# Relu results kept in PSUM, gated sums moved to VectorE, and the weights' split moved to a casting DMA and GpSimd, in a transformer block on eight cores

## The chip, the cores and the metric

The kernel runs on all 8 cores of one Trainium2 chip. Each core works on its own sequence (256 rows of 128 numbers) with its own copy of the weights; the cores exchange nothing. The metric is device time in microseconds of the slowest core, the median over runs.

## What is computed

The block is feed-forward, retrieval, feed-forward (a "macaron"), with the same feed-forward weights in both halves:

```
x = x + 0.5 * ffn(layernorm(x))
x = x + retrieval(layernorm(x))        # causal scores * decay**(distance-1), times x, times out_scale
x = x + 0.5 * ffn(layernorm(x))

ffn(x):  x = x + softmax(q k^T * scale) v Wo + bo          # one attention head of width 128
         gates = softmax(x Wg + bg)                        # 8 experts, none is skipped
         h_e   = relu(x W1_e + b1_e)                       # 128 -> 512
         out_e = h_e W2_e + b2_e                           # 512 -> 128
         return x + sum over e of gates_e * out_e
```

All inputs are float32. The large products are made of three products each in the `fp32r` type: an operand `a` is split into a high half (`a` rounded to fp32r) and a low half (`a - high`, also fp32r), and `a*b` is `lo(a)*hi(b) + hi(a)*hi(b) + hi(a)*lo(b)`.

## The kernel before, in words

All data of one core stays in SBUF; tensors are transposed, so that features lie on the partitions and the 256 rows of the sequence in the free dimension. The outer loop runs over two phases, k = 0 and 1, one for each feed-forward half; between them stands the retrieval. There is no scheduler: each engine has its own instruction list, written out in order, and the lists meet at semaphores.

**A phase.** `attention(k)` makes the normalised rows, q, k, scores, the probabilities (`ex`), the context and at last `zhi` and `zlo`, the halves of the feed-forward's input, and `facc`, the accumulator of the output. Then the feed-forward goes in 16 pairs p = 0 to 15, two for each expert e = p // 2; a pair is 256 of the 512 hidden features as two blocks of 128, each 256 rows wide, so one PSUM bank of 512 columns. `G` numbers pairs over both phases.

- **TensorE** (lines 223 to 426) runs `up(p)`, 6 matmuls into bank `up_ps[G % 4]`, and four pairs later (LAG = 4, line 27) `down(p)`, 6 matmuls into columns 0:256 of `down_ps[e % 4]`: up 4, down 0, up 5, down 1 and so on. `fill(n)` are matmuls on zeros. Up(p) may overwrite its bank once the relus of pair p-4 are done (line 287). Down(p) waits for the pair's high half (322) and, at the third matmul, for its low half (329); for e of 4 and over it also waits for the gated read of expert e-4 (315).
- **ScalarE**, `relu` (lines 474 to 483): two activations with the bias b1, from PSUM into the SBUF buffer `hF`, 6 pairs deep. For the pairs 9, 10, 12, 13, 14 (`HI_ON_ACT`, 48) ScalarE also makes the high half, `hi` (485 to 491, a cast of 512 columns), for the last pair in two pieces (`end_hi`, 493). It also does the softmax's exponentials, the copy of the transposed gates (508), and `dpow` after the first phase (539).
- **VectorE** makes the high half of the other ten pairs (`hi`, 636 to 643), the low half of all (`lo`, 654 to 661; `end_lo`, 645), and in pairs 9 to 14 one `gate(e)` each (685 to 696): (down_ps + b2) * gbc into the SBUF buffer `gated`, two deep. `gate` 0 and 4 wait for `gbc_in` (690). `finish` (698) does expert 7 into `end_gated`.
- **GpSimd** adds `gated` to `facc` (`add`, 810 to 824) and makes `rstd` by a power (799), `center` and `dmask`.
- **SyncE** issues all DMAs on one queue, in this order: x, params, identity, attention weights, eight times `wraw[e]` (both matrices of one expert, 512 KB, line 207), `shp` (208). In each phase it waits for `gT_done`, writes the gates to HBM (`gate_rows`, 212), waits for that, and reads them back spread over all partitions into `gbc`, in two halves of 512 KB (216).

**Splitting the weights** is done once, in phase 0, while the feed-forward already runs. The high halves are casts of 512 columns from `wraw`, 11 on ScalarE (lines 430 to 440, called at 461, 518, 519, 532, 534) and 5 on VectorE (554 to 560, called at 601, 611 and 622 to 624). The low halves are 14 subtractions on GpSimd (804 to 808, experts 0 to 6) and two on VectorE (562, called at 784 and 786). Up(p) of a new expert waits for `w1hi` and `w1lo` (283), down(p) for `w2hi` and `w2lo` (310).

## Time and profile before

| | us |
|---|---|
| runs of the kernel before, median of 3 (lowest, highest) | 92.36 (92.27, 92.96) |
| span of the profiled execution, slowest core (core 6) | 90.6 |
| spans of the eight cores | 89.4 to 90.6 |
| first feed-forward, first up matmul to the end of `end_gated` | 18.56 to 50.19 |
| second feed-forward, the same | 63.04 to 87.48 |

The span runs from the first to the last instruction of the core. The timed 92.36 holds the span and 1.76 us around it, before the first and after the last instruction; the profiled execution has no own time besides its span. TensorE is busy for 85% of the span, VectorE for 78%, ScalarE for 57%, GpSimd for 43%. TensorE's granted clock is full but for two short stretches in the first attention and the very end.

### The profile page before, as it was taken

What the parts mean: (1) busy time and instruction counts of PE and PEld (TensorE: products, weight loads), DVE (VectorE), ACT (ScalarE), POOL (GpSimd) and SP (SyncE); (2) the same over time, 40 slices, a digit from 0 to 9 for tenths busy, and PEclk for the clock granted to TensorE, in tenths of its full rate; (3) what the DMA queues carried; (4) which work ended last, traced back from release to release, by engine and by line L of the source; (5) the groups of instructions that cost most, each with busy time, mean ns of one, the idle gap of its engine ahead of it and who ended that gap; (6) DMA issues with size and microseconds to landing.
All of it is one profiled execution on the core that took longest, in us unless ns stands there. A gap on an engine that the chain in (4) does not pass through costs nothing. (4 is left out here: it accounts for less than half of the span.)

```text
span 90.6 us, 1678 instructions; the slowest of 8 cores (89.4 to 90.6 us)
## 1 busy us (share of the span) xinstructions
PE 76.8 (85%) x569; PEld 70.8 (78%) x569; DVE 70.6 (78%) x161; ACT 51.4 (57%) x127; POOL 39.2 (43%) x43
## 2 busy tenths in 40 slices
PE   4938885589557997989988996999999999999980
PEld 4827774479537976979867995889999999999960
DVE  1055689999999999999997795574499999993950
ACT  6008494706993678877930411462497749799200
POOL 1042479899975572044786613000000001776440
PEclk9996699999999999999999999999999999999997
DMA  1789999991000940000000000000000095000001
GB/s 37 90 241 195 338 315 329 335 305 61 7 4 0 264 199 4 0 7 0 0 0 0 0 0 0 0 7 0 0 0 4 0 270 204 0 0 0 0 4 58
DMA packets 2632, 7.42 MB, mean 82 GB/s; under 512 B 432, under 2 KB 832, under 8 KB 2624
## 3 DMA queue, kind: packets, MB, share of 16 engines
q1 hardware_dynamic: 2624, 7.32, 27.1%
q8 instruction: 4, 0.07, 0.3%
q14 instruction: 4, 0.03, 0.1%
HBM read 7.18 MB, written 0.15 MB: 81 GB/s over the span
## 5 line engine op out<-in xcount | busy, mean ns | idle before, releaser
L482 ACT ACTIVATE hF<-up_ps,pcol 128x256 f32<-128x256 f32 x64 | 26.3, 477 | 12.3 <-PE up_ps L295 12.2
L819 POOL TENSOR_TENSOR facc<-facc,gated 128x256 f32<-128x256 f32 x12 | 12.8, 1065 | 30.5 <-DVE gated L694 29.6
L660 DVE TENSOR_TENSOR hlo<-hF,hhi 128x512 fp32r<-128x512 f32 x30 | 24.4, 813 | 1.6 <-ACT hhi L491 0.2
L348 PE MATMUL down_ps<-hlo,w2hi 128*128 128x256 f32 x64 | 19.0, 297 | 4.1 <-DVE hlo L660 3.5
L289 PE MATMUL up_ps<-zhi,w1lo 128*128 128x256 f32 x64 | 18.0, 283 | 1.5 <-DVE zhi L630 1.5
L342 PE MATMUL down_ps<-hhi,w2lo 128*128 128x256 f32 x64 | 18.3, 288 | 0.3 <-DVE gated L694 0.3
L343 PE MATMUL down_ps<-hhi,w2hi 128*128 128x256 f32 x64 | 17.8, 280 | 0.0
L290 PE MATMUL up_ps<-zhi,w1hi 128*128 128x256 f32 x64 | 17.8, 280 | 0.0
L295 PE MATMUL up_ps<-zlo,w1hi 128*128 128x256 f32 x64 | 17.7, 282 | 0.0
L348 PEld LDWEIGHTS down_ps<-hlo,w2hi 128*128 128x128 f32 x64 | 12.0, 188 | 6.1 <-DVE hlo L660 5.4
L289 PEld LDWEIGHTS up_ps<-zhi,w1lo 128*128 128x128 f32 x64 | 12.0, 188 | 1.8 <-DVE zhi L630 1.7
L227 PE MATMUL up_ps<-zeros 128*128 128x256 f32 x63 | 11.7, 329 | 1.2 <-DVE zeros L750 1.2
L342 PEld LDWEIGHTS down_ps<-hhi,w2lo 128*128 128x128 f32 x64 | 12.0, 188 | 0.9 <-issue 0.5
L643 DVE CAST hhi<-hF 128x512 fp32r<-128x512 f32 x20 | 11.6, 579 | 0.9 <-ACT hF L482 0.9
L290 PEld LDWEIGHTS up_ps<-zhi,w1hi 128*128 128x128 f32 x64 | 12.0, 188 | 0.0
L343 PEld LDWEIGHTS down_ps<-hhi,w2hi 128*128 128x128 f32 x64 | 12.0, 188 | 0.0
L806 POOL TENSOR_TENSOR w1lo<-wraw,w1hi 128x512 fp32r<-128x512 f32 x7 | 9.9, 1412 | 4.9 <-DVE w1hi L556 3.5
L295 PEld LDWEIGHTS up_ps<-zlo,w1hi 128*128 128x128 f32 x64 | 11.9, 188 | 0.0
L808 POOL TENSOR_TENSOR w2lo<-wraw,w2hi 128x512 fp32r<-128x512 f32 x7 | 9.8, 1396 | 2.1 <-ACT w2hi L436 1.6
L227 PEld LDWEIGHTS up_ps<-zeros 128*128 128x128 f32 x63 | 9.7, 224 | 1.2 <-DVE zeros L750 1.2
L694 DVE SCALAR_TENSOR_TENSOR gated<-down_ps,pcol,gbc 128x256 f32<-128x256 f32 x14 | 6.6, 475 | 1.2 <-PE down_ps L348 1.2
L491 ACT CAST hhi<-hF 128x512 fp32r<-128x512 f32 x10 | 6.2, 622 | 0.3
(131 smaller groups left out, 106.4 us busy)
## 6 DMA issues: line engine op xcount, KB each, us to landing
wraw<-experts SPq DMA_DIRECT2D x8, 512.0 KB, 10.8
gbc<-gate_rows SPq DMA_DIRECT2D x4, 512.0 KB, 5.2
shp<-decay_shapes SPq DMA_DIRECT2D x1, 384.0 KB, 14.2
wattn<-attn_weights SPq DMA_DIRECT2D x1, 260.0 KB, 4.3
xs<-x_rows SPq DMA_DIRECT2D x1, 128.0 KB, 2.3
out_rows<-xs SPq DMA_DIRECT2D x1, 128.0 KB, 1.7
ident_t<-identity SPq DMA_DIRECT2D x1, 64.0 KB, 3.5
gate_rows<-gT SPq DMA_DIRECT2D x2, 8.0 KB
```

The source lines that it names most:

```text
L227: pe.matmul(up_ps[2][:, 0:SEQ], zeros[:, 0:P], zeros[:, :], start=True, stop=True)
L289: pe.matmul(dst, w1lo[:, e, tile(d)], zhi[:, :], start=True, stop=False)
L290: pe.matmul(dst, w1hi[:, e, tile(d)], zhi[:, :], start=False, stop=False)
L295: last = pe.matmul(up_ps[(NPAIR * k + p) % NU][:, i * SEQ:(i + 1) * SEQ], w1hi[:, e, tile(d)], zlo[:, :], start=False, stop=True)
L342: pe.matmul(dst, w2lo[:, e, tile(d)], hhi[:, G % NH, cols], start=(d == 0), stop=False)
L343: pe.matmul(dst, w2hi[:, e, tile(d)], hhi[:, G % NH, cols], start=False, stop=False)
L348: return pe.matmul(dst, w2hi[:, e, tile(d)], hlo[:, G % NH, i * SEQ:(i + 1) * SEQ], start=False, stop=(d == DQ - 1))
L482: act.activation(hF[:, G % NH, i * SEQ:(i + 1) * SEQ], up_ps[G % NU][:, i * SEQ:(i + 1) * SEQ], ACT.Relu, bias=pcol[:, COL_B1 + n:COL_B1 + ...
L643: dve.tensor_copy(hhi[:, G % NH, :], hF[:, G % NH, :]).then_inc(hi_vec_done, 1)
L660: dve.tensor_tensor(hlo[:, G % NH, :], hF[:, G % NH, :], hhi[:, G % NH, :].bitcast(F32), ALU.subtract).then_inc(lo_done, 1)
L806: pool.tensor_tensor(w1lo[:, e, :], wraw[:, e, 0, :], w1hi[:, e, :].bitcast(F32), ALU.subtract).then_inc(w1lo_done[e], 1)
L819: pool.tensor_tensor(facc[:, :], facc[:, :], gated[:, e % 2, :], ALU.add).then_inc(sum_done, 1)
```

## The change

It does these things at once:

1. `relu` writes its result back into the PSUM bank that it reads (`up_ps`). The buffer `hF` is gone. The high half (a cast) and the low half (a subtraction) read the PSUM bank. Up(p) now waits until the low half of pair p-4 is done (`last_read`) and no longer for its relus alone.
2. All 15 `hi` of a phase are on ScalarE; VectorE has none. `lo` stands in VectorE's list ahead of the gate of the same pair.
3. The gated products go into columns 256:512 of the `down_ps` banks, and `add` moves from GpSimd to VectorE, right behind each `gate`. The gates stand at the pairs 8, 9, 10, 11, 12 and 14. Down(p) of e of 4 and over waits for the sum and no longer for the gated read.
4. The high halves of the weights are not computed by an engine: GpSimd issues a second DMA of each expert from HBM, with a conversion to fp32r (`cast_w_hi`). Casts 0 to 2 are issued early (0 after x has landed, 1 and 2 behind `center`), cast e+3 behind the low halves of expert e. All 16 low halves are on GpSimd, each expert's waiting for both of its DMAs.
5. `dpow` moves on ScalarE into pair 11 of phase 0; `dmask` and the later `rstd` follow at the end of GpSimd's list.

```diff
@@ tensor @@
+            def last_read(G):
+                k, p = G // NPAIR, G % NPAIR
+                if p == NPAIR - 1:
+                    pe.wait_ge(end_lo_done, PAIR * (k + 1))
+                else:
+                    pe.wait_ge(lo_done, G + 1 - k)
...
-                    pe.wait_ge(w1hi_done[e], 1)
+                    pe.wait_ge(whi_in[e], 16)
                     pe.wait_ge(w1lo_done[e], 1)
                 if G >= NU and i == 0:
-                    pe.wait_ge(relu_done, PAIR * (G - NU + 1))
+                    last_read(G - NU)
...
-                        pe.wait_ge(gate_done, (NE - 1) * k + e - 3)
+                        pe.wait_ge(sum_done, (NE - 2) * k + e - 3)
...
-                    pe.wait_ge(*hi_of(k, p))
+                    pe.wait_ge(hi_done, G + 1 - k)
@@ scalar @@
-                    act.activation(hF[:, G % NH, i * SEQ:(i + 1) * SEQ], up_ps[G % NU][:, i * SEQ:(i + 1) * SEQ], ACT.Relu,
-                                   bias=pcol[:, COL_B1 + n:COL_B1 + n + 1]).then_inc(relu_done, 1)
+                    h = up_ps[G % NU][:, i * SEQ:(i + 1) * SEQ]
+                    act.activation(h, h, ACT.Relu, bias=pcol[:, COL_B1 + n:COL_B1 + n + 1]).then_inc(relu_done, 1)
...
-                act.copy(hhi[:, G % NH, :], hF[:, G % NH, :]).then_inc(hi_act_done, 1)
+                act.copy(hhi[:, G % NH, :], up_ps[G % NU][:, :]).then_inc(hi_done, 1)
...
-                    if p in HI_ON_ACT:
+                    if p < NPAIR - 1:
                         hi(k, p)
@@ vector @@
-                dve.tensor_tensor(hlo[:, G % NH, :], hF[:, G % NH, :], hhi[:, G % NH, :].bitcast(F32), ALU.subtract
+                dve.tensor_tensor(hlo[:, G % NH, :], up_ps[G % NU][:, :], hhi[:, G % NH, :].bitcast(F32), ALU.subtract
...
+            def add(k, e):
+                dve.wait_ge(gate_done, (NE - 1) * k + e + 1)
...
+                if e < NE - 2:
+                    dve.tensor_tensor(facc[:, :], gated[e % 4], facc[:, :], ALU.add).then_inc(sum_done, 1)
...
+                    if p < NPAIR - 1:
+                        lo(k, p)
                     for e in range(NE - 2):
                         if p == GATE_AT[e]:
                             gate(k, e)
-                    if p < NPAIR - 1:
-                        lo(k, p)
+                            add(k, e)
...
-                end_lo(k, 0)
+                for i in range(PAIR):
+                    end_lo(k, i)
                 gate(k, NE - 2)
-                end_lo(k, 1)
+                add(k, NE - 2)
@@ gpsimd @@
+            def cast_w_hi(e):
+                pool.dma_start(whi[:, e, :, :], experts[:, e, :, :]).then_inc(whi_in[e], 16)
...
+            pool.wait_ge(x_in, 16)
+            cast_w_hi(0)
...
-            for e in range(NE - 1):
+            for e in range(1, EARLY_CASTS):
+                cast_w_hi(e)
+            for e in range(NE):
                 split_w_lo(e)
...
+                if e + EARLY_CASTS < NE:
+                    cast_w_hi(e + EARLY_CASTS)
+                if e == EARLY_CASTS:
...
                     pool.tensor_tensor(facc[:, :], facc[:, :], x2T[:, :], ALU.add).then_inc(x2T_added, 1)
```

## Rows read from the trace of the kernel before

**Rows 1.** the page's head

```profile
span 90.6 us, 1678 instructions; the slowest of 8 cores (89.4 to 90.6 us)
```

**Rows 2.** windows of both feed-forwards: PE, PEld, DVE, ACT, POOL busy, PEclk, DMA share, GB/s

```profile
18.56:50.20 31.64, 27.30 (x204) 24.78 (x205) 30.53 (x49) 20.53 (x48) 20.67 (x19) 1.00 0.17 57
...
63.04:87.50 24.46, 24.40 (x203) 23.92 (x204) 20.28 (x45) 16.67 (x41) 7.41 (x8) 1.00 0.14 45
```

**Rows 3.** waits in the first feed-forward (us in total, times, longest)

```profile
PE down_ps L348 <- DVE hlo L660: 3.5, 6, 1.2
```

**Rows 4.** timeline of VectorE and GpSimd, first feed-forward: start, us, instruction

```profile
25.53 1.64 DVE L660 TENSOR_TENSOR hlo<-hF,hhi 128x512 fp32r<-128x512 f32 x1
...
36.62 0.69 DVE L660 TENSOR_TENSOR hlo<-hF,hhi 128x512 fp32r<-128x512 f32 x1
...
43.98 0.47 DVE L694 SCALAR_TENSOR_TENSOR gated<-down_ps,pcol,gbc 128x256 f32<-128x256 f32 x1
44.38 0.83 DVE L660 TENSOR_TENSOR hlo<-hF,hhi 128x512 fp32r<-128x512 f32 x1
...
25.09 1.54 POOL L806 TENSOR_TENSOR w1lo<-wraw,w1hi 128x512 fp32r<-128x512 f32 x1
...
43.54 4.55 POOL L819 TENSOR_TENSOR facc<-facc,gated 128x256 f32<-128x256 f32 x4 [0.76 <-DVE gated L694]
```

**Rows 5.** timeline of ScalarE, second feed-forward

```profile
64.64 0.84 ACT L482 ACTIVATE hF<-up_ps,pcol 128x256 f32<-128x256 f32 x2 [2.84 <-PE up_ps L295]
...
68.85 0.36 ACT L508 COPY gT<-down_ps 8x256 f32<-8x256 f32 x1 [0.35 <-PE down_ps L359]
...
80.16 0.84 ACT L482 ACTIVATE hF<-up_ps,pcol 128x256 f32<-128x256 f32 x2
81.03 0.62 ACT L491 CAST hhi<-hF 128x512 fp32r<-128x512 f32 x1
...
82.99 0.84 ACT L482 ACTIVATE hF<-up_ps,pcol 128x256 f32<-128x256 f32 x2
```

**Rows 6.** waits in the second feed-forward

```profile
ACT hF L482 <- PE up_ps L295: 5.5, 6, 2.8
```

**Rows 7.** ScalarE's groups: the same width read from PSUM and from SBUF

```profile
L500 ACT CAST hhi<-hF 128x256 fp32r<-128x256 f32 x4 | 1.4, 408 | 0.0
...
L451 ACT ACTIVATE x2T<-down_ps 128x256 f32<-128x256 f32 x1 | 0.4, 366 | 0.0
```

**Rows 8.** VectorE's timeline at the end of both feed-forwards

```profile
49.58 0.61 DVE L703 SCALAR_TENSOR_TENSOR end_gated<-down_ps,pcol,gbc 128x128 f32<-128x128 f32 x2 [0.48 <-PE down_ps L348]
...
86.87 0.61 DVE L703 SCALAR_TENSOR_TENSOR end_gated<-down_ps,pcol,gbc 128x128 f32<-128x128 f32 x2 [0.48 <-PE down_ps L348]
```

**Rows 9.** VectorE's timeline at the end of both attentions, and the chain

```profile
9.89 0.43 DVE L556 CAST w1hi<-wraw 128x512 fp32r<-128x512 f32 x1 [1.18 <-DMA wraw<-experts]
...
13.78 1.17 DVE L620 TENSOR_SCALAR ex<-ex,rsum 128x256 f32<-128x256 f32 x1
14.87 1.49 DVE L556 CAST w1hi<-wraw 128x512 fp32r<-128x512 f32 x1
...
18.03 0.28 DVE L630 TENSOR_TENSOR zhi<-up_ps,ub 128x128 fp32r<-128x128 f32 x1
...
60.55 0.35 DVE L620 TENSOR_SCALAR ex<-ex,rsum 128x256 f32<-128x256 f32 x1
```

**Rows 10.** DMA: the queue's timeline, landings, and the rate

```profile
7.83 0.71 SPq L208 DMA_DIRECT2D shp<-decay_shapes  x1
...
DMA to landing us min/median/max: 14.2/14.2/14.2
...
DMA to landing us min/median/max: 4.7/5.2/5.8
...
9.00:12.00 3.00, 2.74 (x18) 2.44 (x18) 2.11 (x5) 1.74 (x5) 1.27 (x1) 0.69 1.01 324
```

**Rows 11.** GpSimd's subtractions of the weights (min/median/max, ns)

```profile
L806 POOL TENSOR_TENSOR w1lo<-wraw,w1hi x7: 1269/1392/1556, 10.4 to 30.1; 128x512 fp32r<-128x512 f32 x7
```

More of the change, by code:

```diff
@@ L139, in macaron @@
         side = down_ps[2:]
+        gated = [b[:, SEQ:2 * SEQ] for b in down_ps]
         uT_ps = (up_ps[0][:, 0:P], down_ps[0][:, 0:P])
@@ L154, in macaron @@
         zeros_set, mhalf_set = sem("zeros_set"), sem("mhalf_set")
-        w1hi_done, w2hi_done, w1lo_done, w2lo_done = (
-            [sem(f"{n}_done{e}") for e in range(NE)] for n in ("w1hi", "w2hi", "w1lo", "w2lo"))
+        whi_in = [sem(f"whi_in{e}") for e in range(NE)]
+        w1lo_done, w2lo_done = ([sem(f"{n}_done{e}") for e in range(NE)] for n in ("w1lo", "w2lo"))
         wvo_ready, wvo_done, bvo_done, bqs_done = (
@@ L188, in macaron @@
         block = ctx.enter_context(nc.Block())
-        def hi_of(k, p):
-            on_act = p in HI_ON_ACT
-            by_act = sum(j <= p for j in HI_ON_ACT)
-            count = k * len(HI_ON_ACT) + by_act if on_act else k * (NPAIR - 1 - len(HI_ON_ACT)) + p + 1 - by_act
-            return (hi_act_done if on_act else hi_vec_done), count
         def tile(t):
@@ L429, in _ @@
         def _(act):
-            def split_w1_hi(e):
-                act.wait_ge(w_in[e], 16)
-                act.copy(w1hi[:, e, :], wraw[:, e, 0, :]).then_inc(w1hi_done[e], 1)
-            def split_w2_hi(e):
-                act.wait_ge(w_in[e], 16)
-                act.copy(w2hi[:, e, :], wraw[:, e, 1, :]).then_inc(w2hi_done[e], 1)
-            def split_w_hi(e):
-                split_w1_hi(e)
-                split_w2_hi(e)
             def attention(k):
@@ L525, in _ @@
                         gates_T(k)
-                    if p in HI_ON_ACT:
+                    if p < NPAIR - 1:
                         hi(k, p)
-                    if k == 0:
-                        for e in range(EARLY_SPLITS, NE):
-                            if p == SPLIT_AT[e - EARLY_SPLITS][0]:
-                                split_w1_hi(e)
-                            if p == SPLIT_AT[e - EARLY_SPLITS][1]:
-                                split_w2_hi(e)
+                    if k == 0 and p == DPOW_AT:
+                        act.wait_ge(shapes_in, 16)
+                        act.wait_ge(log_decay_done, 1)
+                        act.activation(dpow[:, :, :], shp[:, 1, :, :], ACT.Exp, scale=log_decay).then_inc(dpow_done, 1)
                 end_hi(k)
                 if k == 0:
-                    act.wait_ge(shapes_in, 16)
-                    act.wait_ge(log_decay_done, 1)
-                    act.activation(dpow[:, :, :], shp[:, 1, :, :], ACT.Exp, scale=log_decay).then_inc(dpow_done, 1)
                     for t in (1, 0):
@@ L690, in gate @@
                     dve.wait_ge(gbc_in[e * GATE_HALVES // NE], 16 * (k + 1))
-                if e >= 2:
-                    dve.wait_ge(sum_done, (NE - 2) * k + e - 1)
-                dve.scalar_tensor_tensor(out=gated[:, e % 2, :], in0=down_ps[e % 4][:, 0:SEQ],
+                dve.scalar_tensor_tensor(out=gated[e % 4], in0=down_ps[e % 4][:, 0:SEQ],
                                          scalar=pcol[:, COL_B2 + e:COL_B2 + e + 1], in1=gbc[:, e, :],
                                          op0=ALU.add, op1=ALU.mult).then_inc(gate_done, 1)
+            def add(k, e):
+                dve.wait_ge(gate_done, (NE - 1) * k + e + 1)
+                if k == 0 and e == 0:
+                    dve.wait_ge(x2T_added, 1)
+                if e >= 1:
+                    dve.wait_ge(sum_done, (NE - 2) * k + e)
+                if e < NE - 2:
+                    dve.tensor_tensor(facc[:, :], gated[e % 4], facc[:, :], ALU.add).then_inc(sum_done, 1)
+                else:
+                    for t in (1, 0):
+                        dve.tensor_tensor(facc[:, tile(t)], gated[e % 4][:, tile(t)], facc[:, tile(t)], ALU.add
+                                          ).then_inc(end_sum_done, 1)
             def finish(k):
@@ L772, in _ @@
                 for p in range(NPAIR):
-                    if p not in HI_ON_ACT and p < NPAIR - 1:
-                        hi(k, p)
                     if p == 0:
                         gate_sum(k)
+                    if p < NPAIR - 1:
+                        lo(k, p)
                     for e in range(NE - 2):
```

100 lines of the change are left out of this document (21 added, 79 removed).

## The prediction

> **What bounds the kernel now.** I read the page's head first, for the span of 90.6 us [rows 1]. Its shares are averages over unlike stages, so the windows of the two feed-forward halves come next. They do the same matmuls, but the second takes 24.46 us with TensorE busy for 24.40 of them; the first takes 31.64, with TensorE busy for 27.30 and VectorE for 30.53 [rows 2]. The second is bound by TensorE; the first loses about 7 us. The waits of the first half show TensorE waiting for low halves [rows 3], and the timeline shows why these are late: a subtraction on VectorE that takes 0.69 alone takes 1.64 where GpSimd subtracts weights [rows 4], and the weights' casts stand between the relus. So the first half is bound by vector work, and has about 7 us to give; the second has nothing to give but its last 4 us. The sum is made against the span of 90.6; the timed 92.36 lies 1.76 above it, which I take as unchanged.
>
> **Second feed-forward: the high halves on ScalarE.** This half costs time. ScalarE idled 5.5 us in it, waiting for TensorE [rows 6]; 2.84 of that lies ahead of its first relu. Now it gets ten more casts of 0.62. Where it already makes every high half (pairs 13 to 15), relu pairs start at 80.16 and 82.99, two periods of 1.415 without a gap [rows 5]. That is exactly TensorE's pace, so the question is what PSUM does to the period. A read from PSUM is cheaper: 256 columns take 0.366 from PSUM and 0.408 from SBUF [rows 7], so the cast saves 0.04. No row shows ScalarE writing PSUM; I take the same 0.04 for each of the two relus (bounds: 0.04 dearer and 0.08 cheaper each, one and two of the read's differences). Period: 1.415 - 0.12 = 1.295 (1.21 to 1.46). From the first relu at 64.64 [rows 5] to the last: 15 x 1.295 = 19.4, plus 0.4 for the gates' copy of 0.36 and a small exponential, which overlap their neighbours: the last relu pair starts at 84.45, where it starts now at 82.99: +1.5. TensorE loses only about 0.5 at the start (up 4 now waits for the low half of pair 0, which stands behind relu, exponential, cast and subtraction), and this lies under ScalarE's delay.
>
> Behind the last relu 4.49 us pass now until `end_gated` ends at 87.48 [rows 5, 8]. After the change: relus and two casts 1.5; two half subtractions, each below the gate's 0.47 [rows 4], 0.75; the gate 0.45; two half adds 0.55, like the 0.61 of the two half gates [rows 8]; `end_gated` 0.6. Together 3.85, so -0.6: the low half of pair 14 no longer stands behind a gate, and the slow adds on GpSimd are gone. **Second half: +0.9** (-0.1, where TensorE's own 0.5 binds, to +3.3).
>
> **First feed-forward: what goes.** The sixteen weight casts leave both engines, the two weight subtractions leave VectorE, and ten casts of relus move. VectorE's low halves read one operand from PSUM. The row for such an operation beside GpSimd is the gate (PSUM and SBUF inputs): it takes 0.47 while GpSimd adds, and the subtraction with two SBUF inputs right behind it takes 0.83 [rows 4]. So I cost a low half at 0.69, one every 0.60, at all times. The Trainium skill ("SBUF — State Buffer", Who interferes with whom) states this as a rule: a VectorE instruction with at most one SBUF input doesn't contend with GpSimd. By it the bound of 1.64 for a low half is out; without it the sum below would change little, as VectorE waits for something else. The start comes earlier too: behind the last multiply of `ex` (13.78 to 14.95) stand weight casts, to 18.03, while in the second half 2.14 us lie between that multiply's end (60.90) and the first up matmul at 63.04 [rows 2, 9]. So 14.95 + 2.14 = 17.1 for 18.56: -1.5 (to -2.3 if GpSimd no longer stretches the multiply from 0.35 to 1.17; -0.5 if the attention weights land 1 us late behind cast 0). This is gained only if nothing later binds.
>
> **First feed-forward: what is late next.** Three chains, worked out to the end of `end_gated`, now 50.19 [rows 8].
> - ScalarE: 17.1 + 1.6 (63.04 to 64.64 in the second half) + 19.4 + 0.4 + 0.5 for `dpow` + 3.85 = 42.9.
> - GpSimd: each expert costs two subtractions of 1.29 (between 1.27 and the median 1.39 [rows 11]) and, for five of them, a DMA issue. No row shows an issue on GpSimd; the bounds are SyncE's 0.71 for one DMA [rows 10] and one subtraction, 1.39; I take 1.0. `wraw[0]` is there at 9.89 today [rows 9]; with cast 0 beside it I take 11.5. Then w1lo of expert 7 is done at 11.5 + 7 x 2.58 + 5 x 1.0 + 0.9 (x added to `facc`, an estimate: half the columns) + 1.29 = 36.8; then up 14, down 10 and up 15, 0.7 each (half a period of 1.415), and the 3.85 above: 42.8.
> - The gates' rows. This is the one that I expect to bind. All SyncE's DMAs share a queue, and `gate_rows` and `gbc` stand behind the eight `wraw` and `shp`. Today these are through at 7.83 + 14.2 = 22.0, before the gates exist. Now 8 x 0.512 MB of casts go the same way, and the DMA engines were already full (share 1.01 at 324 GB/s [rows 10]). By the time `shp` is through, seven casts have been issued: 3.6 MB at 0.324 MB/us are 11.1 us, less 1.5 for what was free before 7 us: `shp` lands at 31.6. SyncE waits for `gate_rows`, issues at about 32, and `gbc` lands 4.7 later at best [rows 10]: 36.7, while gate 0 stands in VectorE's list at pair 8, reached at about 31. The gate is in front of low half 9, so up 13 and all behind it wait. From gate 0 VectorE then has six gates with adds (0.85 each: 0.40, 0.35 and two short waits on itself) 5.1, six low halves 3.6, two half ones 0.7, gate and adds of expert 6 0.95, `end_gated` 0.6: 11.0. End: 47.7; at the bounds (equal turns, engine rate 10% higher or a cast earlier) 45.5 to 49.
>
> **First half: 50.19 - 47.7 = -2.5.** The Trainium skill ("DMA: Bandwidth & Descriptors", SWDGE vs HWDGE vs iDMA) says that each DMA engine takes turns between GpSimd's queue and the hardware queues. By exact halves while casts are outstanding `shp` would land at 33 and the sum be 1.4 us worse; the term above goes by the bytes alone.
>
> The retrieval keeps its chain: `dmask` and `dpow` are done earlier, but nothing waited for them in the chain, so I cost them at nothing; if `rstd` were late behind them it would cost the wait of one 0.7 power, but they end before the first half does.
>
> Sum: -2.5 + 0.9 = -1.6. 92.36 - 1.6 = 90.8.
>
> **Rivals.**
> - *The gates' rows are not held.* If the engines move more than 324 GB/s or `gate_rows` passes, the gates come by 33 and the first half ends at 44 (11.0 behind them, and near what GpSimd and ScalarE allow): -6.2 + 0.9 gives 87.1. For it: the rate in rows 10 is a mean of 3 us, of one core. Against: a share of 1.01 leaves nothing. Chance 0.2.
> - *Slower: the converting DMA is slow.* No row shows one. Plain ones take 0.512/0.324 = 1.6 us each alone, 3.2 at half rate. With c us for each cast, the last lands at about 5 + 8c, then 1.3, 2.1 and 3.85 as above. This exceeds 49.3 (where the first half gives only what the second loses) from c = 4.6. At c = 5 the half ends at 52.3: 92.36 + 2.1 + 0.9 = 95.4. For it: a conversion touches each element, and GpSimd must build the descriptors between subtractions. Against: `gbc` with its spread read moves 0.5 MB in 4.7 to 5.8 [rows 10] with its latency, so even odd transfers stay near this point. Chance 0.15. The skill's SBUF page warns that a VectorE instruction in a two-port mode keeps GpSimd from writing descriptors; with the casts gone few of those are left while casts are issued, so it adds nothing to this chance.
> - *ScalarE's relu gains nothing in PSUM.* The period is 1.42 to 1.46: the second half loses 2.7 and the first still ends by the gates: 92.6. Chance 0.2.
>
> **How the numbers follow.** The forecast, 90.8, has 0.45, with an own range of 89 to 92.3. What a measurement here can tell from no change is about 1%: 91.4 and 93.3. Of the forecast's 0.45, 0.33 lie under 91.4 and 0.12 above; the gates' rival gives 0.2 faster; that of ScalarE 0.03 faster, 0.09 same and 0.08 slower; the slow DMA 0.15 slower. Sums: faster 0.56, same 0.21, slower 0.23. The range from 87.2 to 95.0 leaves out half of each outer rival.
>
> **What would show it.** Right: relu pairs 1.25 to 1.34 apart in the second half without idle time, its `end_gated` about 1 us later relative to its first up matmul; in the first half a wait of VectorE's gate 0 for a `gbc` DMA near 36, `shp` landing past 30, low halves of 0.69 everywhere; the first up matmul near 17. Wrong: relu periods of 1.4 and over; casts that take over 4.6 us each with TensorE waiting for w1lo; or gate 0 without a wait.

## The result, and the profile after

Measured beside each other, before took 92.51 us (median of 4 runs, 92.27 to 92.96) and after 95.86 (4 runs, 94.71 to 96.01). The ratio is 1.033 with an interval of 1.029 to 1.037: slower by about 3.4 us, where 1.6 us faster was forecast. The execution profiled below took 94.71, with a span of 92.6. Some executions of these kernels run slower, with a lower granted clock on some cores: the ratios and intervals here leave them out, the medians do not.

Windows of both feed-forwards of after, and then of short stretches of the first (us, busy time of PE, PEld, DVE, ACT, POOL, then PEclk, DMA share, GB/s), beside [rows 2]:

```profile
17.00:51.40 34.40, 28.06 (x206) 27.12 (x207) 21.73 (x43) 22.61 (x52) 23.05 (x22) 0.90 0.64 191
64.00:89.50 25.50, 24.70 (x203) 24.01 (x203) 18.48 (x43) 21.06 (x51) 0.00 (x0) 1.00 0.13 42
...
27.00:30.00 3.00, 2.22 (x11) 1.77 (x10) 0.69 (x1) 1.99 (x5) 0.00 (x0) 0.61 1.00 315
30.00:33.00 3.00, 1.61 (x13) 1.64 (x14) 0.69 (x1) 0.75 (x3) 2.96 (x3) 0.96 0.59 209
33.00:36.00 3.00, 3.00 (x16) 3.00 (x16) 0.69 (x1) 2.17 (x5) 2.98 (x4) 0.50 0.79 157
```

The first half takes 34.4 us in place of 31.6, although VectorE is now busy for 21.7 us of it in place of 30.5. The vector work that bound it is gone, and nothing came of it. From 27 to 30 us GpSimd does nothing at all. From 33 to 36 TensorE is busy throughout and yet gets only 16 matmuls done, against 27 or 28 in three us at full clock: the granted clock is 0.50 there, half of 2.4 GHz, behind three us in which TensorE was busy for 1.61.

Waits of the first feed-forward (us in total, times, longest), beside [rows 3]:

```profile
PEld up_ps L286 <- issue: 8.7, 5, 2.9
...
POOL wlo L758 <- DMA whi<-experts: 6.5, 3, 3.9
PE up_ps L286 <- POOL wlo L758: 5.2, 3, 2.7
```

Here `wlo` and `whi` are the low and high halves of the weights of both matrices, and a wait put down to "issue" is one for which the profile names no releaser. TensorE no longer waits for low halves of relus, but for low halves of weights (line 286 is the first product of an up block), and GpSimd, which makes these, waits for the casting DMAs. GpSimd's timeline shows where:

```profile
6.76 1.15 POOL L753 DMA_DIRECT2D whi<-experts  x2
15.49 1.26 POOL L758 TENSOR_TENSOR wlo<-wraw,whi 128x512 fp32r<-128x512 f32 x1 [7.58 <-DMA whi<-experts]
...
18.11 0.58 POOL L753 DMA_DIRECT2D whi<-experts  x1
...
30.04 1.25 POOL L758 TENSOR_TENSOR wlo<-wraw,whi 128x512 fp32r<-128x512 f32 x1 [3.86 <-DMA whi<-experts]
...
43.07 1.28 POOL L758 TENSOR_TENSOR wlo<-wraw,whi 128x512 fp32r<-128x512 f32 x1
```

The cast of expert 3, issued at 18.11, is what the subtraction at 30.04 waited for. It is done at 31.29, and TensorE goes on at 31.39:

```profile
31.39 0.36 PE L286 MATMUL up_ps<-zhi,wlo 128*128 128x256 f32 x1 [2.17 <-issue]
...
41.95 0.35 PE L286 MATMUL up_ps<-zhi,wlo 128*128 128x256 f32 x1 [0.32 <-issue]
```

From 31.39 to 50.5 the second of these is TensorE's only pause. The last w1lo is done at 44.35, and the block that needs it starts at 44.85 without a wait. The DMA issues (KB each, median us from issue to landing) beside [rows 10]; `shp`, issued at 8.34, lands at 31.8:

```profile
wraw<-experts SPq DMA_DIRECT2D x8, 512.0 KB, 16.1
whi<-experts POOLq DMA_DIRECT2D x8, 512.0 KB, 11.1
gbc<-gate_rows SPq DMA_DIRECT2D x4, 512.0 KB, 5.7
shp<-decay_shapes SPq DMA_DIRECT2D x1, 384.0 KB, 23.5
```

Between the halves nothing changed: 12.73 us from the first `end_gated` to the second first up matmul, 12.85 before. In the second half ScalarE's timeline shows the new period [rows 5], 1.333 us, and VectorE's the end [rows 8]:

```profile
84.42 0.82 ACT L461 ACTIVATE up_ps<-up_ps,pcol 128x256 f32<-128x256 f32 x2
85.27 0.59 ACT L469 CAST hhi<-up_ps 128x512 fp32r<-128x512 f32 x1
85.75 0.82 ACT L461 ACTIVATE up_ps<-up_ps,pcol 128x256 f32<-128x256 f32 x2
```

```profile
88.61 0.49 DVE L647 TENSOR_TENSOR facc<-down_ps,facc 128x128 f32<-128x128 f32 x2
89.02 0.60 DVE L655 SCALAR_TENSOR_TENSOR end_gated<-down_ps,pcol,gbc 128x128 f32<-128x128 f32 x2
```

### The profile page after: what moved, and what is told of

It is laid out like the page before. It is cut to its first block, busy times and chain, and to the rows that moved or that the text cites. A ratio compares the mean times of both kernels' runs of the same rounds, so it can differ in the third digit from the quotient of the medians.

```text
span 92.6 us, 1638 instructions; the slowest of 8 cores (89.7 to 92.6 us)
## 1 busy us (share of the span) xinstructions
PE 78.1 (84%) x569; PEld 73.7 (80%) x569; DVE 56.7 (61%) x150; ACT 55.1 (59%) x136; POOL 29.7 (32%) x37
## 4 chain that ended last, share of the span: by engine, by line
PE 31%; DMA 28%; issue 14%; DVE 11%; ACT 9%; POOL 4%; POOLq 1%; DVEq 0%
DMA whi<-experts 26%; ACT up_ps L461 6%; PE up_ps L286 4%; PE down_ps L344 4%; PE down_ps L339 4%; PE down_ps L338 4%; DVE down_ps L631 4%; PE up_ps L287 3%; PE up_ps L292 3%; DVE hlo L600 2%; DMA xs<-x_rows 2%; ACT hhi L469 2%; POOL wlo L759 1%; POOL wlo L758 1%; PE down_ps L362 1%
## 5 line engine op out<-in xcount | busy, mean ns | idle before, releaser
L461 ACT ACTIVATE up_ps<-up_ps,pcol 128x256 f32<-128x256 f32 x64 | 26.1, 448 | 11.1 <-PE up_ps L292 11.0
L600 DVE TENSOR_TENSOR hlo<-up_ps,hhi 128x512 fp32r<-128x512 f32 x30 | 20.7, 689 | 17.0 <-ACT hhi L469 16.9
L286 PE MATMUL up_ps<-zhi,wlo 128*128 128x256 f32 x64 | 19.1, 300 | 8.2 <-POOL wlo L758 5.2
L338 PE MATMUL down_ps<-hhi,wlo 128*128 128x256 f32 x64 | 18.7, 294 | 0.0
L344 PE MATMUL down_ps<-hlo,whi 128*128 128x256 f32 x64 | 18.7, 296 | 0.0
L287 PE MATMUL up_ps<-zhi,whi 128*128 128x256 f32 x64 | 18.5, 290 | 0.0
L339 PE MATMUL down_ps<-hhi,whi 128*128 128x256 f32 x64 | 18.4, 289 | 0.0
L292 PE MATMUL up_ps<-zlo,whi 128*128 128x256 f32 x64 | 18.3, 292 | 0.0
L469 ACT CAST hhi<-up_ps 128x512 fp32r<-128x512 f32 x30 | 17.6, 585 | 0.8
L758 POOL TENSOR_TENSOR wlo<-wraw,whi 128x512 fp32r<-128x512 f32 x8 | 10.2, 1275 | 14.1 <-DMA whi<-experts 14.0
L759 POOL TENSOR_TENSOR wlo<-wraw,whi 128x512 fp32r<-128x512 f32 x8 | 10.4, 1303 | 0.0
## 6 DMA issues: line engine op xcount, KB each, us to landing
whi<-experts POOLq DMA_DIRECT2D x8, 512.0 KB, 11.1
shp<-decay_shapes SPq DMA_DIRECT2D x1, 384.0 KB, 23.5
```

The costliest lines, as they stand in the source:

```text
L286: pe.matmul(dst, w1lo[:, e, tile(d)], zhi[:, :], start=True, stop=False)
L287: pe.matmul(dst, w1hi[:, e, tile(d)], zhi[:, :], start=False, stop=False)
L292: last = pe.matmul(up_ps[(NPAIR * k + p) % NU][:, i * SEQ:(i + 1) * SEQ], w1hi[:, e, tile(d)], zlo[:, :], start=False, stop=True)
L338: pe.matmul(dst, w2lo[:, e, tile(d)], hhi[:, G % NH, cols], start=(d == 0), stop=False)
L339: pe.matmul(dst, w2hi[:, e, tile(d)], hhi[:, G % NH, cols], start=False, stop=False)
L344: return pe.matmul(dst, w2hi[:, e, tile(d)], hlo[:, G % NH, i * SEQ:(i + 1) * SEQ], start=False, stop=(d == DQ - 1))
```

## The experiments

Each is an edit of after, or of the version M that e4 introduces. Where no interval matters, only the median stands. Before took 92.8 to 93.1 beside them.

**e1: one plain copy in place of eight.** Only expert 0 is copied plainly; the low halves of experts 1 to 7 are computed from that copy, so their values are left out.

```diff
-            for e in range(NE):
+            for e in range(1):
                 sp.dma_start(wraw[:, e, :, :], experts[:, e, :, :]).then_inc(w_in[e], 16)
...
-                pool.tensor_tensor(w1lo[:, e, :], wraw[:, e, 0, :], w1hi[:, e, :].bitcast(F32), ALU.subtract).then_inc(w1lo_done[e], 1)
+                pool.tensor_tensor(w1lo[:, e, :], wraw[:, 0, 0, :], w1hi[:, e, :].bitcast(F32), ALU.subtract).then_inc(w1lo_done[e], 1)
```

> The changed kernel with one plain weight DMA in place of eight: only expert 0's raw weights are loaded, and all low halves are taken against them (so the low halves of experts 1 to 7 are not the right numbers); the eight converting DMAs stay. Theory A (the DMA engines are full, and the converting DMAs are late because the same bytes are read twice and the plain queue gets the larger part): the casts land 2 to 4 us after their issue instead of 11, GpSimd no longer waits for them beyond the first, the first feed-forward ends near 44 instead of 51.3, and the time is near 89. Theory B (a converting DMA is slow by itself, over 4 us each): the casts still land 4 to 6 us apart, expert 7's low half is done at 40 or later, and the time is 94 or more.

104.02 us, slower than anything else. The casts did land after 3.8 us (median), so alone they are quick. But now this stood in VectorE's timeline, where the same operation takes 0.18 us in the second half of after:

```profile
24.29 11.27 DVE L611 TENSOR_TENSOR lsh<-lg,nlmx 128x16 f32<-128x16 f32 x1
```

It has 16 columns and two SBUF inputs, and GpSimd ran subtractions and DMA issues back to back all the while. A second mechanism, then, beside the traffic.

**e2: plain copies in place of converting ones** for experts 1 to 7, into a tile of their own; all matmuls and subtractions use expert 0's high halves, so the other experts' are left out.

```diff
+                dst = whi if e == 0 else wdup
-                pool.dma_start(whi[:, e, :, :], experts[:, e, :, :]).then_inc(whi_in[e], 16)
+                pool.dma_start(dst[:, e, :, :], experts[:, e, :, :]).then_inc(whi_in[e], 16)
```

> The changed kernel with the DMAs of experts 1 to 7 on GpSimd's queue made plain copies of the same size into a spare buffer, waited for as before; all high halves used are those of expert 0 (so the result leaves out the other experts' high halves). Theory A (shared engines): the DMAs land as late as the converting ones, median near 11 us, and the time is within 1% of the changed kernel's 95.9. Theory B (conversion is slow): they land in half of that, and the time falls to about 91.

97.31 us (1.047, 1.041 to 1.054), with a median landing of 11.6. Without the conversion nothing gets faster; what costs is the second transfer. That plain copies take 1.5 us more than converting ones, over 2 runs, nothing here explains.

**e3: high halves of pairs 0 to 7 on VectorE**, the casting DMAs kept.

```diff
+HI_ON_ACT = (8, 9, 10, 11, 12, 13, 14)
...
-                    if p < NPAIR - 1:
+                    if p in HI_ON_ACT:
                         hi(k, p)
```

> The changed kernel with the high halves of pairs 0 to 7 on VectorE (a cast from PSUM), 8 to 14 on ScalarE; everything else stays. If ScalarE's period of 1.33 is what bounds the second feed-forward, its last relu pair starts 1 to 1.5 us earlier relative to its first up matmul (18.4 to 19 us after the first relu instead of 20.1), and the first feed-forward changes by under 0.7, as it waits for the casts: 94 to 95. The rival (TensorE waits for the low halves, which now stand behind VectorE's casts): no gain or a loss.

96.05 us (1.032, 1.028 to 1.037), no gain over after. In the second half the relus took 19.30 us in place of 20.08; GpSimd still waited 16.9 us for casts.

**e4, the version M: as e3, and no casting DMA.** The high halves of the weights are casts on ScalarE (14) and VectorE (2) again, all low halves stay on GpSimd. Not shown are the functions of these casts and the calls in the attention.

```diff
+W_SPLITS = {0: ((1, 3),), 1: ((0, 4),), 2: ((1, 4),), 3: ((0, 5),), 4: ((1, 5),), 5: ((0, 6),), 6: ((1, 6), (0, 7)), 7: ((1, 7),)}
...
-                pool.dma_start(whi[:, e, :, :], experts[:, e, :, :]).then_inc(whi_in[e], 16)
...
+                    if k == 0 and p in W_SPLITS:
+                        for n, e in W_SPLITS[p]:
+                            (split_w1_hi, split_w2_hi)[n](e)
```

> As e3, but without the converting DMAs: the weights' high halves are casts again, 14 on ScalarE and 2 on VectorE, the 16 low halves stay on GpSimd. The difference to e3 is the DMAs alone. Theory A or B alike: the first feed-forward then ends 6 to 8 us earlier than in the changed kernel (43 to 45 instead of 51.3), and the time is 86 to 88, under the kernel before. If the first half were bound by GpSimd's 16 subtractions or by the wait of a pair's bank for its low half, it would gain under 3 us and end at 92 or more.

87.60 us (0.944, 0.940 to 0.947): better than both kernels, and 8.4 us below e3, from which it differs by the DMA and by the sixteen casts on engines that stand in for it. Windows of both halves of M:

```profile
17.00:45.12 28.12, 25.80 (x213) 24.99 (x212) 26.73 (x55) 23.71 (x57) 18.14 (x15) 1.00 0.31 87
58.00:83.40 25.40, 24.55 (x205) 24.10 (x205) 23.06 (x51) 17.65 (x43) 0.00 (x0) 1.00 0.13 43
```

The granted clock is full throughout, and TensorE is busy for 25.8 of 28.1 us.

**e5 and e6: other orders of the casts.** e5 issues seven at the start and the eighth behind the first two subtractions (first edit below; it was meant to queue all eight); e6 also holds each plain copy on SyncE until the cast of the expert two before has landed (both edits).

```diff
-EARLY_CASTS = 3
+EARLY_CASTS = 7
...
+                if e >= 2:
+                    sp.wait_ge(whi_in[e - 2], 16)
```

> GpSimd queues all eight casting DMAs at the start (the last seven behind each other from 6.8 us) in place of three, so that none is issued behind a subtraction. Theory A: the loss of the first half is that the eight casts come late, for two reasons that are to be told apart: they share full DMA engines with the plain copies (their queue got 4.19 MB in the time in which the plain one got more), and the fourth to eighth are issued only behind subtractions that themselves waited (18.1, 21.2, 25.6, 32.5, 36.2 us; the engines were busy at 0.59 only in 30 to 33 us). If the late issue is the larger part, the wait for the fourth expert (3.9 us) and the later ones shrink, the engines stay full until all 8.4 MB are in (about 34 us), and the time falls by 2 to 4 us, to 92 to 94. If the sharing alone is the cause, nothing falls by over 0.5 us and the casts' landings stay at the same times as now. Rival B: TensorE's stall comes from VectorE's operations with two SBUF inputs that wait beside GpSimd's subtractions: then packing these closer makes it worse, 96 us or more, with the softmax of the gates' shift over 3 us.

> As the run with all casts queued early, and the plain copy of expert e is issued only when the cast of expert e-2 has landed, so that the plain queue cannot fill the engines ahead of the casts. Theory A (shared engines): pairs land in the order in which they are needed, the first at about 8 to 9 us in place of 15.4, and GpSimd begins its subtractions at about 12 us; first up matmul near 16 us, no wait of GpSimd above 1.5 us afterwards, time 90 to 92, about 2 us under the run without it. If the share between the queues is not what holds the casts back, the casts land as before and the time is that of the run without it or up to 2 us more, as each plain copy then starts late. Rival B (VectorE waiting beside GpSimd): the time does not fall below 94, and the shift of the gates' softmax takes over 3 us.

97.88 (1.049, 1.046 to 1.052) and 97.94 us. Neither order helps, but not because the issue did not matter. In e5 expert 3's w1lo came at 28.08 and the last at 41.98, both earlier than in after. In its place the gates' rows were late: on all eight cores gate 0 waited 3.5 to 6.9 us for `gbc` (in e6 4.8 to 7.3), on the slowest so:

```profile
42.68 0.49 DVE L631 SCALAR_TENSOR_TENSOR down_ps<-down_ps,pcol,gbc 128x256 f32<-128x256 f32 x1 [6.89 <-DMA gbc<-gate_rows]
```

TensorE then stood still for 3.95 us, until 44.51. In e6 GpSimd waited another 8.3 us for plain copies. Bytes issued earlier for one chain are late for another.

**e7 and e10: e1 with a pause of GpSimd**, until the gates' shift `lsh` (e7, below) or the whole softmax (e10, with `gts_done` in its place) is done.

```diff
             for e in range(NE):
+                if e == 2:
+                    pool.wait_ge(zlo_done, 1)
+                    pool.wait_ge(lsh_done, 1)
                 split_w_lo(e)
```

> The run with only expert 0's plain copy (the other experts' low halves are computed from that copy, so their values are left out) took 104.0 us, with VectorE's shift of the gates' logits (128x16, two SBUF inputs) at 11.3 us beside back-to-back subtractions of GpSimd. Here GpSimd waits before the subtractions of expert 2 until this shift and the low half of z are done, and is otherwise unchanged. Theory: VectorE's operation with two SBUF inputs is served only when GpSimd pauses; then the shift takes 0.2 us or so, the low half of z 0.5 us or up to one subtraction (1.8 us), and the time falls by 8 us or more, to 90 to 96. Rival: the long operation is itself waiting for something else (a DMA's write, the table load, TensorE), and the pause only adds its own length: 104 or more, with the shift still at 3 us or more.

> As the run with one plain copy and a pause of GpSimd, but the pause lasts until the whole softmax of the gates is done, as its last multiplication (two SBUF inputs) took 12.65 us on one core of that run and 3.3 us on another, and about 0.2 on the cores that ended at 85.4 to 86.0 us. (The low halves of experts 1 to 7 are computed from expert 0's copy, so their values are left out.) Theory: with neither half of the traffic nor the starved operations left, all cores end alike at 85 to 87 us of span, 87 to 89 us in time, so that doubling the traffic costs the changed kernel about 7 us. Rival: the long operations come from something else and turn up again, a core above 90 us.

e7: 2 runs far apart, 92.72 and 98.77 us; even the slower is 5 us below all of e1. In the slower one, which is the one profiled, the cores' spans went from 85.4 to 97.0. On the slowest core the standing had moved to the next operation behind the pause:

```profile
20.60 12.65 DVE L622 TENSOR_TENSOR gts<-lex,lrc 128x16 f32<-128x16 f32 x1
```

e10: 93.05 us, spans 85.8 to 91.1, no operation of VectorE above 3.3 us. The 87 to 89 expected was missed: one core of eight stayed under a span of 87. On the slowest, the clock was 0.50 from 24 to 27 us, and the chain ran through the gates' rows: 4.81 us for `gate_rows`, 6.04 for `gbc`.

**e9: after itself with the pause** of e10.

> The changed kernel, and GpSimd waits before the subtractions of expert 2 until VectorE's low half of z and the softmax of the gates are done; nothing else differs. With one plain copy in place of eight, this kind of pause took the chip's undisturbed cores from over 92 us of span to 85.4. Theory A (the doubled traffic is the larger part, VectorE's waiting beside GpSimd a smaller one): here the casts still land at 15, 20, 23 and 30 us, so the pause buys only the 2.5 us of the long shift on the cores that have it, and part of that is covered by waits for the casts: 94 to 96 us. Theory B (VectorE's waiting is the larger part even in the changed kernel): 89 to 91 us. If the pause only delays GpSimd: 97 us or more.

96.18 us, as after: there the casts bind, and GpSimd's pause gains nothing. The long `lsh` came back in spite of it (2.70 us, while expert 1 is subtracted, ahead of the pause), so what it costs in after stays untested.

**e8: M with all high halves on ScalarE** (`HI_ON_ACT = tuple(range(15))`).

> As the run without casting DMAs (87.6 us), but all fifteen high halves of relu's results per feed-forward stand on ScalarE, as in the changed kernel; in that run the first eight stood on VectorE. Against the changed kernel this undoes the casting DMA alone. Theory: part by part the move of the high halves is a loss. Second half: relu pair every 1.333 us as in the changed kernel, 20.1 us from first to last in place of 19.3, +0.8 to +1.1 us. First half: ScalarE has 21.3 us of relus and high halves and 16 halves of weights at 0.52 to 0.62 us each behind its first relu or just ahead of it, about 30 us from 17 us on, so the last relu comes at 45 to 47 in place of 40.8: +4 to +6. Sum 92 to 94.5 us, within 1.5 us of the kernel before. Rival: if TensorE and not ScalarE sets the first half even then, only the +1 of the second half is seen, 88.6 us.

92.34 us (0.993, 0.990 to 0.995). So all high halves on ScalarE cost 4.7 us against M's sharing (pairs 0 to 7 on VectorE; before had ten pairs there), and the casting DMA 3.5 even beside it.

**e11: M with the gated sums on GpSimd**, and the gated products in four SBUF buffers.

```diff
-                    dve.tensor_tensor(facc[:, :], gated[e % 4], facc[:, :], ALU.add).then_inc(sum_done, 1)
+                    pool.tensor_tensor(facc[:, :], facc[:, :], gated[:, e % 4, :], ALU.add).then_inc(sum_done, 1)
```

> The run without casting DMAs and with high halves shared (87.6 us), and the gated sums go back to GpSimd, with gated rows in SBUF (four buffers). In that run VectorE is busy 26.7 of 28.1 us of the first half and 23.1 of 25.4 of the second. Theory: TensorE sets both halves, so that taking 7 sums of 0.35 to 0.5 us from VectorE wins under 0.5 us in either half; the sums on GpSimd (0.75 us each) begin only when its subtractions end, at 34.5 us, and catch up by the last one: 87.0 to 88.2 us, the same within 1%. Rival: VectorE bounds, then 85.5 to 86.5 us. Rival: GpSimd's sums come late at the end of each half or hold up VectorE's operations with two SBUF inputs there, then 88.5 to 90 us.

87.75 us: in M the place of the sums makes no difference.

**e12: M with relu's results in SBUF.** The halves are made from there, and an up block waits for relus alone again.

```diff
-                    act.activation(h, h, ACT.Relu,
+                    act.activation(hF[:, G % NH, i * SEQ:(i + 1) * SEQ], h, ACT.Relu,
```

> The run without casting DMAs and with high halves shared (87.6 us), and relu's results go to SBUF again, as before the change: the low halves then have two SBUF inputs beside GpSimd's subtractions, and ScalarE's relu takes 477 in place of 448 ns and its high half 622 in place of 585 ns. Theory: in the second half GpSimd is idle and TensorE sets the pace, so under 0.5 us is lost there; in the first half the low halves go from 0.69 to between 0.8 and 1.7 us while GpSimd subtracts (until 34.5 us), VectorE had only 1.4 us to spare, so the first half grows by 3 to 8 us: 90.5 to 96 us. Rival: the low halves slip in between two subtractions at 0.8 us each, then at most 1.5 us is lost and the time is 87.6 to 89.1 us, and keeping relu in PSUM was no part of the gain.

95.17 us (1.025): keeping relu in PSUM is worth 7.6 us to M. VectorE's timeline beside the subtractions:

```profile
32.32 1.50 DVE L635 CAST hhi<-hF 128x512 fp32r<-128x512 f32 x1
33.85 1.64 DVE L652 TENSOR_TENSOR hlo<-hF,hhi 128x512 fp32r<-128x512 f32 x1
```

In M both take 0.69, reading PSUM.

**e13 and e15: M with the doubled traffic, which no computation waits for.** In e13 (first line below) GpSimd issues the eight duplicates where after issues its casts; in e15 (last line) SyncE does, each behind its plain copy.

```diff
+                pool.dma_start(wdup[:, e, :, :], experts[:, e, :, :]).then_inc(dup_in[e], 16)
...
+                sp.dma_start(wdup[:, e, :, :], experts[:, e, :, :]).then_inc(dup_in[e], 16)
```

> The run without casting DMAs and with high halves shared (87.6 us), in which GpSimd also issues the eight DMAs of the changed kernel at the changed kernel's places, into a tile that nobody reads: the doubled traffic and GpSimd's issue of it, without anything of the computation waiting for it. The high halves come from the engines. Theory A1: the loss sits in the wait for the casts themselves, as they land after 11 us; the plain copies then come later here too (median landing from 11.0 to about 16 us), yet an expert's weights are needed only every 2.7 us, from 11 us on; GpSimd issues for 8 x 0.57 us more: 88.5 to 90 us. Theory A2: the doubled traffic delays the plain copies, and with them every half of the weights, whoever casts them: 93 to 96 us, as with the casts. If traffic that nobody waits for costs nothing: 87.2 to 88 us.

> The run in which nobody waits for the doubled traffic took 96.5 us in place of 87.6, and in it VectorE's product for qk_scale (128x1, two SBUF inputs) stood for 5.93 us on six of eight cores. Here the same eight duplicates are plain copies issued by SyncE, each behind its expert's own copy, and GpSimd issues no DMA at all. Theory T (traffic): the plain copies land late as there (median about 17 us, the last about 26 us), the splits behind them too, and the gates' rows queue behind duplicates: 92 to 97 us. Theory S (a VectorE operation with two SBUF inputs that starts beside GpSimd's subtractions stands for much longer when GpSimd issues DMAs between them): no VectorE operation above 1.8 us on any core, and the time falls to 88 to 91 us, the rest being traffic.

96.54 (1.036, 1.031 to 1.041) and 97.73 us (1.057, 1.049 to 1.066). In e13 VectorE's product for `qk_scale` stood for 5.93 us on six of eight cores; in e15 no operation of VectorE in this stretch took over 1.4 us on any core, and the loss is as large. So the time of theory S misses. In e15's order, where each duplicate stands ahead of the next plain copy, traffic costs 10.1 us without any issue of GpSimd; in e13, with the issues of after, traffic and long operation together cost 8.9. From e15's chain of waits, up to the first gate (start, us, what):

```profile
12.50 16.47 DMA wraw<-experts
28.99 0.62 ACT whi L441
...
31.13 8.22 DMA gate_rows<-gT
39.37 4.04 DMA gbc<-gate_rows
```

First a plain copy that took 16.5 us; then 8 KB of gates that took 8.2 us, behind `shp` (issued at 17.89, landed at 39.2) and the duplicates; in M the DMA that waits for them was issued 1.3 us after them. The chain of e13 runs through the gates too: 7.94 us for `gate_rows`, 3.85 for `gbc`.

**e14, e16, e17: M with two casting DMAs**, of experts 6 and 7, issued between subtractions beside the gates' softmax (e14, 18.3 and 21.6 us), behind it (e16, about 24) and ahead of all subtractions (e17, 5.5). The edit shown is e14's; the others move the two issues.

```diff
+CAST_BY_DMA = (6, 7)
+W_SPLITS = {0: ((1, 3),), 2: ((0, 4),), 3: ((1, 4),), 5: ((0, 5),), 6: ((1, 5),)}
...
+                if e in (1, 2):
+                    pool.dma_start(whi[:, e + 5, :, :], experts[:, e + 5, :, :]).then_inc(whi_in[e + 5], 16)
```

> The run without casting DMAs and with high halves shared (87.6 us), with the high halves of the last two experts alone made by casting DMAs, issued at about 18 and 21 us when most plain copies are in, and the engine casts of the others spread over more pairs of ScalarE. Theory: the casts land after 4 to 6 us (3.7 us was measured with free engines), long before they are needed at about 36 us, ScalarE loses 4 x 0.5 us of work in the first half, TensorE's few waits for its results shrink: 86.6 to 87.6 us. Rival: TensorE alone sets the first half: 87.6 us as before, within 0.4. Rival: the transfers collide with the last plain copies, the decay shapes and the gates' rows, and the gates' rows bind: 88.5 us or more.

> The run with two late casts took 93.0 us, with VectorE's product for qk_scale at 6.1 us beside GpSimd's subtractions and the two issues (18.3 and 21.6 us). Here GpSimd issues both casts only after the softmax of the gates is done, at about 24 us, when VectorE has no operation with two SBUF inputs left in the first half. Theory S: qk_scale 1.24 us and the multiplication of the gates 1.1 us again, the casts land within 5 us, at about 29 us, before they are needed at 33 to 36: 86.8 to 88.2 us. Rival T (the traffic itself costs, by colliding with the decay shapes and the gates' rows): the gates' rows land after 36 us and the time is 89 us or more.

> The same two casts (experts 6 and 7), issued at the start, before GpSimd's first subtraction, so that no DMA is issued between subtractions. Theory S: no VectorE operation above 1.8 us; the casts take engines from the plain copies early, which land 2 to 3 us later, and the first splits with them: 88.5 to 90.5 us. Rival: that a casting DMA is in flight or was issued at all makes VectorE's operations long, whenever it was issued: one of 2.7 us or more, 91 us or more.

92.99, 88.56 and 87.65 us. The bytes are the same; the place of the issue makes 5.3 us. VectorE's timeline in e14, GpSimd's beside it, and VectorE's in e17:

```profile
18.59 6.08 DVE L768 TENSOR_TENSOR qk_scale<-pcol 128x1 f32<-128x1 f32 x1
```

```profile
18.33 0.74 POOL L826 DMA_DIRECT2D whi<-experts  x1
19.10 1.30 POOL L810 TENSOR_TENSOR wlo<-wraw,whi 128x512 fp32r<-128x512 f32 x1
20.34 1.29 POOL L812 TENSOR_TENSOR wlo<-wraw,whi 128x512 fp32r<-128x512 f32 x1
21.57 0.57 POOL L826 DMA_DIRECT2D whi<-experts  x1
22.16 1.27 POOL L810 TENSOR_TENSOR wlo<-wraw,whi 128x512 fp32r<-128x512 f32 x1
23.38 1.26 POOL L812 TENSOR_TENSOR wlo<-wraw,whi 128x512 fp32r<-128x512 f32 x1
24.60 0.72 POOL L832 TENSOR_TENSOR facc<-facc,x2T 128x256 f32<-128x256 f32 x1
```

```profile
18.69 1.25 DVE L768 TENSOR_TENSOR qk_scale<-pcol 128x1 f32<-128x1 f32 x1
```

A product of 128 numbers stood from 18.59 to 24.67, through four subtractions and an issue, and with it every relu, as VectorE works in order. e16 is 0.9 us behind e17; its casts share the engines with the gates' rows (3.73 and 4.21 us in its chain), which fits the difference but is not tested apart.

## Why the prediction was wrong

**The step that failed is the GpSimd chain of the first half.** It let cast 0 land by 11.5 us and then counted subtractions and issues only, to a last w1lo at 36.8. The waits for the other seven casts stood in it at nothing. The subtractions began at 15.49 (+4.0) and waited three times more for casts (1.40, 3.86 and 1.20: +6.5); the issues took 0.57 each and not 1.0 (-2.2), the rest of the work 0.7 less. That is 7.6 later by this sum, and 44.35 was measured, 7.5 later.

Which link of that chain bound is not the last one. By the same terms w1lo of expert 3 would have been done at 11.5 + 3 x 2.58 + 3 x 1.0 + 1.29 = 23.5; it was done at 31.29, and from there the half ran at TensorE's pace. Ten up and fourteen down blocks were left, at 0.7 each 16.9 us; 1.5 more went to the 16 matmuls at half clock (0.213 us apart in place of 0.117), 0.3 to the wait for expert 6, 0.4 is unassigned: 50.5, and 0.8 later `end_gated` ended. TensorE's backlog and its clock are terms that no chain of the forecast had. On cores 0, 5 and 7 the last w1lo did bind as well, by 0.35 to 0.54 us near 44. I had worked out that the engines were full, and from this that `shp` would land at 31.6 (31.8 measured), but did not put the casts themselves, in the same full engines, ahead of the subtractions that need them. The first half ended at 51.33, not at 47.7: the 3.6 us by which the span missed the forecast (92.6 for 89.0) are these. The time outside the span was 2.1 and not 1.76, and the median lies 1.2 above the profiled execution; these parts no profile explains.

**The gates' rows** were issued as forecast: `gbc` at 31.90 ("about 32"); its first half landed at 37.9, 6.0 us later where 4.7 was taken (36.7). On the slowest core they did not bind, as gate 0 was reached only at 38.88, behind its low half. So "gate 0 waits" missed there; on cores 2, 3, 5 and 7 gate 0 waited 0.3 to 2.2 us for `gbc`, without a wait of TensorE that follows from it. Where the weights come earlier, in e5, e6 and e10, this chain does bind: the forecast had it right, but it was not the longest.

**Start of the first half:** first up matmul at 17.0, forecast 17.1, but for another reason. `zhi` was ready at 15.40; the matmul waited for the first low half of the weights, done at 16.75. The attention gave more than forecast, and the late cast 0 took the difference: that the number fits is luck.

**Low halves** took 0.69 from PSUM everywhere, as costed. e12 shows what this was worth, 7.6 us in M. How much of it is left in after, behind the wait for weights, no run shows.

**Second half:** +1.1, forecast +0.9. The period is 1.333 and not 1.295: the relu gains 0.03 in PSUM (0.448 for 0.477) and the cast 0.04 (0.585 for 0.622), where 0.04 was taken for each, and 0.01 of the period is unassigned. From the last relu to the end 3.87, forecast 3.85.

**The rivals.** "The converting DMA is slow" named the right time, 95.4, for a wrong cause: plain copies in place of the casts land as late and are no faster (e2), and with one plain copy in place of eight a cast lands in 3.8 us (e1). What costs is that all weights travel twice through engines that are full already; in M plain duplicates cost 10.1 us (e15), the loss that the casts cost it (8.4) or more. What I had against this rival, that a transfer of this size stays near its own 4.7 us, was a landing in an empty queue. "ScalarE gains nothing in PSUM" is refuted by the period. "The gates' rows are not held" gave 87.1 as the time without the traffic; M, with ScalarE relieved too, takes 87.6, which is near it but no proof.

**Where the gain went.** By parts, beside M: relu in PSUM -7.6 (e12); gated sums, 0 (e11); all high halves on ScalarE, +4.7 (e8); casting DMA, +3.5 behind that and +8.4 without (after against e8, e3 against M). So relu in PSUM was a gain, the sums were free, and the other two a loss. The losses do not add up (4.7 and 3.5 together give 8.2, and the DMA costs 8.4 without the other): with the DMA in place, sharing the high halves gains nothing (e3 against after). The earlier `dpow` was not tested.

**The rules that were weighed.** The gates' rows landed as the sum by bytes had them, and not later as by exact halves. The Trainium skill's rule ("DMA: Bandwidth & Descriptors", SWDGE vs HWDGE vs iDMA) of turns between the queues is not refuted by that: in e6, where plain copies were held back, the subtractions began at 13.49, in e5 at 15.99, so what one queue carries does delay the other. What share each gets no run here shows. The Trainium skill's rule on ports ("SBUF — State Buffer", Who interferes with whom) has a condition that the prediction left out: a VectorE instruction with at most one SBUF input does not contend with GpSimd when it is outside the modes that use both port pairs. It holds for the low halves (0.69 from PSUM, 1.64 from SBUF, e12). The same section of the Trainium skill says that a cast can enter such a two-port mode: e12's 1.50 for a cast between SBUF tiles beside GpSimd, against 0.42 for one of this shape in M while GpSimd waits, agrees. For the two-port modes it says that whoever issues first holds the shared pair for its whole instruction. If that went for two SBUF inputs as well, VectorE would wait for one instruction of GpSimd; e1, e7 and e14 do not agree: 11.27, 12.65 and 6.08 us against GpSimd instructions of 1.3 us.

## What to carry to other kernels

Before moving work from an engine to a DMA, look at what the DMA engines carry in that stretch: where their share is 1.0, as here, added bytes delay what is queued with them, the small transfers that others wait for too. Issuing them earlier does not remove the delay but moves it to another chain (e5). Put the new transfer's landing into the chain of the work that needs it, for each piece and not only the first, and look for the link from which the bottleneck engine can no longer catch up. Keep DMA issues of GpSimd out of stretches in which it computes from SBUF and VectorE has exposed operations on SBUF inputs; and keep a value that VectorE shares with ScalarE in PSUM while GpSimd works.

## What the runs showed of the hardware, not expected

- **A tiny VectorE operation can stand for many of GpSimd's.** In the kernels in which GpSimd issued DMAs between back-to-back subtractions while such operations were due (after, e1, e2, e3, e5, e6, e7, e9, e10, e13, e14), one of VectorE's with two SBUF inputs took 2.7 us or more on some core; the longest were 12.65 (e7, 128x16), 11.27 (e1) and 6.1 (e14, 128x1, on all eight cores). In those without issues there (before, M, e8, e11, e12, e15, e16, e17) no operation of VectorE in the first half took over 1.8. What it is in the issue that holds VectorE, and why it is freed at one pause and not at the next, stays open.
- **Converting in a DMA** showed no cost: 97.31 us with plain copies, 95.86 with converting ones, median landings of 11.6 and 11.1.
- **Clock.** After waits for weights TensorE's granted clock was 0.50 (1.2 GHz) from 33 to 36 us of after, with the engine busy throughout: 16 matmuls, against 27 or 28 at 2.4 GHz. So this wait cost 1.5 us more than its length.
- **A DMA issue on GpSimd** took 0.57 us for 512 KB, 0.73 for the first.
